# Two groups of 32 partitions for the bends of a deformable convolution

## What was changed

The tanh is taken twice from the same four rows, into rows 0 to 3 and into rows 32 to 35 of `th`. Bends 0 and 2 are spread from rows 0 to 31 and bends 1 and 3 from rows 32 to 63, each by a product that contracts 32 rows. The ones in `pick` move with them. In the first block of the layer bend 3 is issued right behind bend 2, ahead of the last side tap, and bend 2 stands behind three side taps instead of two. In the second block the order stays. `QS[q]` is `slice(32 * q, 32 * q + 32)`.

```diff
             def bend(n2, i):
-                if i == 0:
-                    pe.wait_ge(tanh_ok, n2 + 2)
+                if i < 2:
+                    pe.wait_ge(tanh_ok, n2 * 2 + (i + 3))
                 pe.wait_ge(bc_used, n2 * 4 + (i + 1))
-                mm(p_du[:, 1 + i % 2, :], pick[:, i, :], th[:], start=True, stop=True).then_inc(bc_mm, 1)
+                mm(p_du[:, 1 + i % 2, :], pick[QS[i % 2], i, :], th[QS[i % 2], :],
+                   start=True, stop=True).then_inc(bc_mm, 1)
...
                 centre(n, rb, 0)
                 centre(n, rb, 1)
-                later(0)
-                later(1)
+                for i in range(3):
+                    later(i)
                 bend(n2, 2)
-                later(2)
+                bend(n2, 3)
                 later(3)
-                bend(n2, 3)
...
             def bends(n2, block):
                 act.wait_ge(off_sum, n2 + 2)
                 act.wait_ge(bc_mm, n2 * 4 + 4)
-                fn(th[0:4, :], acc[0:4, :], ACT.Tanh, bias=off_b[:, block:block + 1]).then_inc(tanh_ok, 1)
+                for at in (0, 32):
+                    fn(th[at:at + 4, :], acc[0:4, :], ACT.Tanh, bias=off_b[:, block:block + 1]).then_inc(tanh_ok, 1)
...
     for n in range(4):
-        pick[n, n, :] = 1
+        pick[32 * (n % 2) + n, n, :] = 1
```

More of the change, by code:

```diff
@@ L1354, in offset_sum @@
                 dve.wait_ge(off_mm, n2 + 1)
-                dve.wait_ge(tanh_ok, n2 + 1)
+                dve.wait_ge(tanh_ok, n2 * 2 + 2)
                 off, a4 = [grid(p_du[32 * dx:32 * dx + 4, 0, :]) for dx in range(3)], grid(acc[0:4, :])
@@ L1503, in layer1 @@
                 residual(n20, BLOCKS // 2 - 1, 1)
-            for s, n in ((tanh_ok, 1), (o2_mm, 4)):
+            for s, n in ((tanh_ok, 2), (o2_mm, 4)):
                 dve.sem_inc(s, n)
```

## The program it belongs to

```python
def dsconv(x, off_w, off_b, dsc_w, dsc_b, gn_g, gn_b, morph):
    off = jnp.tanh(conv2d(x, off_w, off_b, pad=1))
    bend = snake_cumsum(off[:, :K] if morph == 0 else off[:, K:])
    if morph == 0:
        ys, xs = hh + bend, ww + spread
    else:
        ys, xs = hh + spread, ww + bend
    sampled = bilinear_gather(x, ys, xs)
    out = jnp.einsum('bckhw,ock->bohw', sampled, dsc_w) + dsc_b[None, :, None, None]
    return relu(group_norm(out, gn_g, gn_b, groups=O // 4))

def dysnake_conv(x, p):
    a = silu(conv2d(x, conv0_w, conv0_b, pad=1))
    bx, by = dsconv(x, ..., morph=0), dsconv(x, ..., morph=1)
    return silu(einsum(concatenate([a, bx, by]), fuse_w) + fuse_b)
```

## Baseline

| | |
|---|---|
| median of three runs | 9163.33 us |
| the profiled execution's own time | 9172.35 us |
| its span | 9170.5 us |
| TensorE busy (matmuls) | 6918.6 us, 75% |
| VectorE busy | 7043.2 us, 77% |
| ScalarE busy | 3425.2 us, 37% |
| GpSimd busy | 5403.4 us, 59% |
| mean granted clock of TensorE | 0.735 of full speed |
| one recorded pass of the first convolution (L696) | 592 ns |
| granted clock in three stretches of layer 1 (1690 to 1720, 1840 to 1980, 1980 to 2100 us) | 1.00, 0.99, 0.99 |

### Profiler output for the unedited kernel

How to read it: one execution, slowest core, us unless ns; L and a number is a source line. 1 busy time by engine, 2 the same in 40 slices (tenths; PEclk the granted TensorE clock), 3 DMA queues, 4 the chain that set the end, 5 groups by cost and what they waited for, 6 DMA issues and landing times. The chain is left out here.

```text
span 9170.5 us, 79096 instructions
## 1 busy us (share of the span) xinstructions
PE 6918.6 (75%) x14768; PEld 2230.4 (24%) x14768; DVE 7043.2 (77%) x10881; ACT 3425.2 (37%) x4831; POOL 5403.4 (59%) x4162
## 2 busy tenths in 40 slices
PE   6676676899766667689976666668996666666899
PEld 1111111344211111134411111113441111111344
DVE  6999999832699999974179999997417999999741
ACT  4444444122444444421244444432124444443212
POOL 6888888000688888800068888880006888888000
PEclk6666666899666666699966666669996666665999
DMA  5666666000466666600056656660005665665000
GB/s 139 165 161 161 165 162 164 34 9 16 133 168 161 159 165 163 169 23 9 16 138 169 163 157 169 161 167 19 9 16 146 165 162 160 165 161 161 19 9 18
DMA packets 363844, 1072.06 MB, mean 117 GB/s; under 512 B 43056, under 2 KB 61880, under 8 KB 361400
## 3 DMA queue, kind: packets, MB, share of 16 engines
q1 hardware_dynamic: 363448, 1068.36, 43.1%
HBM read 992.69 MB, written 75.50 MB: 116 GB/s over the span
## 5 line engine op out<-in xcount | busy, mean ns | idle before, releaser
L456 POOL TENSOR_TENSOR arena<-arena 128x512 f32<-128x512 f32 x2048 | 2715.1, 1355 | 2226.7 <-DMA arena<-scr 2208.8
L447 POOL TENSOR_TENSOR arena<-arena 128x512 f32<-128x512 f32 x2048 | 2582.4, 1268 | 853.2 <-DVE arena L1300 357.4
L901 ACT ACTIVATE p_six<-arena,a_neg 128x512 f32<-128x512 f32 x1536 | 1033.1, 685 | 2366.7 <-DVE p_six L1272 1435.9
L534 PE MATMUL p_six<-arena,w_spread 32*128 32x512 f32 x1024 | 867.5, 939 | 524.2 <-DVE arena L1229 524.0
L553 PE MATMUL p_y<-arena,gather 128*32 128x512 f32 x4096 | 813.5, 879 | 38.2 <-POOL arena L447 36.8
L528 PE MATMUL p_misc<-arena,copy_b 32*128 32x512 f32 x512 | 528.8, 1133 | 238.9 <-ACT arena L883 233.6
L1462 DVE TENSOR_TENSOR arena<-arena,img 128x512 f32<-128x512 f32 x64 | 44.1, 693 | 735.7 <-ACT arena L1063 735.7
L1247 DVE TENSOR_TENSOR p_six<-p_six,arena 128x512 f32<-128x512 f32 x512 | 356.0, 695 | 296.0 <-ACT p_six L901 160.7
L883 ACT ACTIVATE arena<-p_misc 128x512 f32<-128x512 f32 x512 | 302.8, 591 | 640.8 <-PE p_misc L528 640.8
L528 PE MATMUL p_misc<-arena,copy_c 32*128 32x512 f32 x512 | 422.5, 917 | 131.7 <-DVE arena L1217 79.5
L513 PE MATMUL p_misc<-arena,w_bc 128*128 128x512 f32 x256 | 229.7, 1051 | 387.1 <-ACT arena L856 387.1
(11 more groups left out here) (163 smaller groups left out, 12646.9 us busy)
## 6 DMA issues: line engine op xcount, KB each, us to landing
arena<-scr SPq DMA_DIRECT2D x1536, 512.0 KB, 4.9
arena<-scr SPq DMA_DIRECT2D x512, 256.0 KB, 5.1
scr<-arena SPq DMA_DIRECT2D x448, 128.0 KB, 3.6
xt<-in_x_pair SPq DMA_DIRECT2D x64, 256.0 KB, 4.9
arena<-in_x SPq DMA_DIRECT2D x4, 4096.0 KB, 12.8
out<-arena SPq DMA_DIRECT2D x32, 512.0 KB, 2.7
wx<-in_block SPq DMA_DIRECT2D x8, 1920.0 KB, 8.6
c_dsc<-in_dsc SPq DMA_DIRECT2D x1, 768.0 KB
```

Of the source, the lines that this page charges most:

```text
L447: nc.gpsimd.tensor_tensor(S[:, gi % 2, q, :], S[:, gi % 2, q, :], crep[:, buf, q, :], ALU.mult).then_inc(w_ready, 1)
L456: nc.gpsimd.tensor_tensor(g[:, gi % 2, q, :], du_s[:, q, :], brep[:, q, :], ALU.mult).then_inc(g_done, 1)
L534: mm(dec[:, q, :], w_spread[QS[q], gi % GPH, :], delta[QS[q], buf, gi // GPH, :], start=True, stop=True).then_inc(delta_mm, 1)
L901: fn(dec[:, q, :], src, ACT.Exp, scale=a_neg[:, gi:gi + 1]).then_inc(exp_done if q else exp0_done, 1)
```

## On the chip

Slower: a run takes 0.6% more time than it did.

The changed kernel took 9217.92 us (median of five runs, 9208.92 to 9223.56) beside 9163.33 us before. The ratio is 1.006 with a 95% interval of 1.0046 to 1.0073: it became slower by 0.6%, where 9143 us was forecast.

What follows compares the result with a forecast made beforehand. It took the tap and tanh loop (20.03 us a step) to bound the first block and VectorE the second; gains of 13 and 9 us, about 22, with losses 20, gave 9143 us, range 9131 to 9162.

Steps and rivals of the forecast that it cites:

- a pass takes 0.43 us throughout: Both blocks' sampling steps in layer 1: TensorE passes counted at about 0.43 us each, 40 in time in the first block.
- the two products of a pair run together: Both blocks: paired bend products overlap on TensorE, so 44 passes become 40 in time (first block) and 38 become 34 (second).
- The loop from bends over taps, evictions and tanh: First block: TensorE's work from bend 0 to the last tap, then eviction, edges and tanh, sets a step of about 20.03 us.
- gaining 0.54: First block: a loop step gets 0.54 us shorter; six such steps in four images give 13 us.
- VectorE alone would need 19.86 us a step: First block: moving bend 3 ahead of the last side tap removes VectorE's 0.71 us wait, leaving 19.86 us of 20.57.
- The 0.35 us a step in the second block: Second block: with 34 passes (14.6 us) VectorE rules the step, and some 0.35 us of 16.3 us go.
- the 9 us of its loop: Second block: about 26 steps, each some 0.35 us shorter, give 9 us.
- The stated way to the slow side: Pairs run one after the other: first block about 21.03 us a step, second gains nothing; 11 us slower, chance of slower 0.08.

## Afterwards

### Why the forecast of 9143 us was wrong

**The main cause.** Products that contract 32 rows, together with a longer stand of TensorE ahead of them, dropped its clock from 2.4 to 1.2 GHz in 22 of the 24 loop steps of the first block, so that a steady step took 24.0 us instead of 20.57 us. (A stand is the time in which TensorE has nothing to run just ahead of bend 0; the loop is the six steps of an image in which it still makes side taps.) The first block grew by 47.6 us in four images, while the whole kernel grew by 54.6 us in the medians and 50.3 us in the profiles. With idle products of 128 rows issued into the stand (2.03 us became 0.73 us), and nothing else altered, that block fell from 699.7 to 656.1 us. Seven kernels, counted in the same way:

| kernel | rows of a bend's product | stand | loop steps with a fall, of 24 | first block, four images |
|---|---|---|---|---|
| before | 128 | 1.38 us | 0 | 652.1 us |
| half the columns for bends 0 and 1 | 128 | 1.38 us | 0 | 635.0 us |
| the new order alone | 128 | 2.03 us | 10 | 670.0 us |
| two groups in the old order | 32 | 1.38 us | 17 | 694.2 us |
| one group in the old order, no overlap | 32 | 1.38 us | 19 | 706.3 us |
| the whole change | 32 | 2.03 us | 22 | 699.7 us |
| the whole change, stand filled | 32 | 0.73 us | 6 | 656.1 us |

**That a pass takes 0.43 us throughout was the step that failed.** The forecast counted passes and multiplied by the spacing at full clock. In the changed kernel about seven microseconds of each later step ran at a spacing of 0.85 us. Each half of the cause lowers the clock in part of the steps: with the new order but 128 rows, TensorE stood the same 2.03 us and the clock fell in 10 of 24 steps; with 32 rows and the stand of before, in 17 or 19. In the second block, products of 32 rows without such a stand ran at a clock of 1.00 (2020 to 2060 us in the changed kernel).

**It is the products of 32 rows and not the overlap.** With 32 rows, no overlap and a stand of 1.38 us as before, the clock fell in 19 of 24 loop steps and the kernel took 9256.58 us. With 128 rows and half the columns for two of the four bends, so that TensorE had about as little to do as with an overlap, it fell in none and the kernel took 9139.15 us. The Trainium skill, "TensorE: Matmul & The Clock Gate", section "What's actually happening", says that the clock is set by how busy the engine has been recently. The traces agree in that each fall of the loop came in a stand or within 2.9 us behind one. By recorded busy time the two kernels are alike, though: at full clock each stands 1.38 us, in a step of 21.32 us (32 rows) and of 19.88 us (half the columns). What the record of busy time doesn't show is that the same 44 passes took 0.75 us a step longer with 32 rows (21.32 instead of 20.57 us), in short stalls at the changes between 32 and 128 rows. Whether these stalls lower the clock or the rows that stand empty, no run here separates.

**That the two products of a pair run together was right for one of the two pairs of a step, and its size was off.** Four passes of the pair of bends 2 and 3 occupied 1.05 us (1753.64 to 1754.69 us) where 0.86 us was taken and one behind the other would be 1.72. The pair behind the tanh did not overlap: bend 1 waits for the second tanh, and at full clock the pair held TensorE for 1.78 us (1691.38 to 1693.16 us), where it was 1.82 us before. The Trainium skill, same page, section "Why this matters for your kernels", says that products on distinct groups of 32 rows run concurrently, and that a single product of 32 rows takes the same time as one of 128. The first agrees with the pair of 1.05 us. The second agrees once the change of rows is counted apart: between products of full rows, one such product took 1.05 us of TensorE's time (1705.42 to 1706.47 us with the groups in the old order) where one of 128 rows took 0.86 us (1745.82 to 1746.68 us before), and two of them one behind the other took 1.91 us (2030.23 to 2032.14 us with 32 rows and no overlap) instead of 1.72, so 0.19 us more in either case.

**The loop from bends over taps, evictions and tanh was rightly named as the next limit, but it was mis-sized.** It was put at 20.03 us; at full clock it measured 20.80 us. The pair behind the tanh took 0.92 us more than the sum allowed it, and each change between 32 and 128 rows cost about 0.2 us; against that, bend 0 began behind the first tanh, where the sum counted both. So by this one step the first block would have lost 0.23 us a step instead of gaining 0.54, even with the clock kept: 24 x 0.23 = 5.5 us, an estimate. With the stand filled, where 18 of 24 steps kept the clock, the first block took 4.0 us more than before.

**That VectorE alone would need 19.86 us a step was right.** With half the columns for bends 0 and 1, the step was 19.88 us.

**The 0.35 us a step in the second block came true, and so did the 9 us of its loop, but the end of the stage took most of it back.** The steady step went from 16.31 us to 15.96 us (2034.23 to 2050.19 us), and VectorE's wait of 0.39 us for the offset product is gone. From the third to the eighth offset product of an image, five steps, the four images together gained 9.2 us; that 20 steps gave what 26 were to give is luck, as one step of each image gained 0.8 us. From the eighth to the end of the stage they lost 7.3 us. In three of the images the clock fell there, as it did not before, and these lost 2.2 to 2.3 us each, the fourth 0.5 us. Image 1, the end of the stage before and after (length, busy us of TensorE, its weight loads, VectorE, ScalarE and GpSimd, granted clock, DMA share, GB/s):

```profile
2089.00:2112.00 23.00, 21.57 (x50) 9.11 (x49) 18.53 (x33) 4.81 (x7) 0.00 (x0) 1.00 0.07 23
2100.00:2122.00 22.00, 19.43 (x41) 7.82 (x40) 15.88 (x27) 4.12 (x6) 0.00 (x0) 0.92 0.08 24
```

So the stage as a whole shrank by only 2.3 us. Its first 34 us ran at a mean clock of 0.90, before as after.

**The stated way to the slow side happened in half, and it was not the main loss.** It was that the pairs would run one after the other and cost 11 us. In the first block one pair of each step did, the one behind the tanh; the other pair, and both pairs of a step of the second block, ran together.

### What to carry to other kernels

Before products are cut to fewer rows to run side by side, look at what TensorE does just ahead of them: behind a stand, products of 32 rows cost this kernel half the clock for several microseconds in 22 of 24 steps, and in the steady steps of the second block, behind other work, they didn't. Give the change between partial and full rows a price of its own (about 0.2 us for each change here, so about 0.4 us for a product or pair between products of full rows), and re-size every loop that lies within a few per cent of the one that is being shortened. Count the falls step by step: the mean clock of a whole stage was 0.97 in the kernel before and 0.96 to 0.97 with the new order alone, while the loop had none in the one and ten in the other. If a stand can't be avoided, idle products of full rows inside it can cost less than the stand does: here they took back 43.6 of 47.6 us in the stage.

### What the runs showed of the hardware that was not expected

- Of two kernels with the same stand of 1.38 us, the one with products of 32 rows, none overlapping, ran the first block at a mean clock of 0.90 to 0.91 with a fall in 19 of 24 loop steps, and the one with 128 rows over fewer columns at 0.97 with none, although the first was busy for 166 us of its 180 us and the second for 140 us of its 159. Part of the 166 us is the slower clock itself.
- The same stand did not always have the same effect: with 128 rows the clock fell in 10 of 24 steps with a stand of 2.03 us, and with 32 rows in 6 of 24 with a stand of 0.73 us.
- A product of 32 rows between products of 128 rows held TensorE for 1.05 us instead of 0.86 us, and the passes next to it on both sides took about 0.1 us longer each (eight passes between two such products 3.65 us, from 1706.47 to 1710.12 us with the groups in the old order, instead of 3.44 us, from 1746.68 to 1750.12 us before). In the second block, with 32 rows and no overlap, this made the step 0.79 us longer at a clock of 1.00.
- Whether the fall comes from the rows that stand empty or from these short stalls at the change of rows was not tried separately. The stalls remain a rival: 0.65 us of additional stand with full rows (2.03 instead of 1.38 us) brought a fall in 10 of 24 steps, and 0.75 us of stalls a step with 32 rows brought one in 19 of 24.
